# Expert rows weighted at eviction and scattered by addition into a sum in DRAM, in a two-FFN, one-attention block

## The chip, the core and the metric

The kernel runs on one core of a Trainium2 chip. The engines are PE (TensorE, matrix multiplications into PSUM), DVE (VectorE), ACT (ScalarE), POOL (GpSimd, which also issues indirect DMAs) and SP (SyncE, which issues most other DMAs). The metric is device time of one execution in microseconds (us), the median of three runs.

## The reference

```python
x = x + 0.5 * ffn(layernorm(x), router_w, w1, w2, bias)
x = x + attention(layernorm(x), wq, bq, wk, bk, wv, bv, wo, bo)
x = x + 0.5 * ffn(layernorm(x), router_w, w1, w2, bias)
```

x is 4 batches of 1024 tokens of 256 float32. The FFN is a mixture of 8 experts (256 to 1024 to 256, gelu between). Each token has a first and a second choice of expert, with the softmax of the router's logits as weights. For each choice every expert takes at most 512 tokens, in order; later ones are dropped:

```python
scores = softmax(xf @ router_w)
expert_weights, top_experts = top_k(scores, 2)
for k in range(2):
    y = dispatch(xf, top_experts[:, k], w1, w2, capacity=512)   # rows of dropped tokens are 0
    out = out + y * expert_weights[:, k][:, None]
return out + bias
```

Attention is causal, with 16 heads of 16 and rotary positions.

## The kernel before, in words

The order on every engine is written out by hand, with semaphores between the engines. X, all 4096 tokens, stays in SBUF as 4 batches of 8 tiles of 128 tokens. There are five stages.

1. **Routing of the first FFN**, batch by batch: statistics and normalisation on VectorE (`stats_dve`, `norm_dve`), logits and ranks on TensorE, choice and slot on VectorE (`choice_dve`, `slot_dve`). `slot_dve` gives each token and choice a row in `expert_rows` (DRAM), signals `route`, and then works out the weights, 0.5 times the softmax and zero where the token is dropped, into `WP`. `route_pool` scatters the normalised rows with 16 indirect DMAs per batch; each row carries its token's number as a 257th float. SP has filled `expert_rows` (16 DMAs) and `token_out` (8 DMAs, 8 MB) with zeros before, and loads the first expert's weights when both are done. GpSimd reports `sent` for the first two batches when their rows have landed; VectorE waits for that before it normalises the batch after next into the same buffer.
2. **First FFN**, 8 experts, seven of them in a loop and the last written out. Each expert e has two blocks, k = 0 and 1, for the 512 rows of first and second choices. A block is eight steps f of an up projection (`up`, 6 matmuls), gelu on ScalarE, a split into a high and a low part on VectorE (`HH`, `HL`), and a down projection two steps later (`down`, 12 matmuls into `Y`). At a block's end ScalarE evicts `Y` to `YS` (line 542) and GpSimd scatters `YS` with four indirect DMAs into `token_out`, at a row for each token and choice (`scatter_pool`, line 642); rows without a token go out of bounds (`NOWHERE`). `stored_pool` waits for the landing and frees `YS` for the next expert. Between its scatters GpSimd splits the next expert's weights (`split_low`) and adds the FFN bias to an eighth of X (`ffn_bias_pool`).
3. **Between them**, SP loads batch 0's rows of `token_out` into `G` and `A`, and VectorE adds them to X with the weights `WP` (`combine_dve`, `add_rows_dve`, line 688).
4. **Attention**, 4 batches of 48 steps, with TensorE, ScalarE and VectorE interleaved step by step; `side_dve` places the next batch's four `combine_dve` parts at steps 0, 1, 9 and 10, and the routing of the second FFN for the batch before. SP brings the rows in `G` (`y_sync`).
5. **Second FFN and the end.** Like stage 2. SP then loads all 4096 rows of the first choices (`GF0`) while the last block runs, and VectorE adds them (`first_rows_dve`, between the casts of the last block). When the last scatters have landed, SP loads the second choices (`GF1`), VectorE adds them batch by batch, and ScalarE's queue stores X to the output.

The lines that set the end and the wait between the batches:

```python
            for c, rows in enumerate((GF0, GF1)):                       # SP, line 1300
                sp.wait_ge(ff[1][f"y_out{c}"], Y_OUT)
                for b in range(NB):
                    sp.dma_start(rows[b][:, :, :], y_rows(b, c)).then_inc(...)
                if b + 2 < NB:                                          # GpSimd, line 1485
                    for c in range(TOPK):
                        pool.wait_ge(rt[0][f"scattered{c}"], SCATTERED * (b + 1))
                    pool.sem_inc(rt[0]["sent"], 1)
```

## Time and profile before

| | us |
|---|---|
| median of 3 runs | 1802.43 (1799.41 to 1803.57) |
| the profiled execution | 1799.65 |
| its span, first to last instruction | 1797.8 |

| engine | busy us | share of the span | instructions |
|---|---|---|---|
| PE | 1501.5 | 84% | 10048 |
| DVE | 1118.6 | 62% | 2599 |
| ACT | 774.8 | 43% | 1634 |
| POOL | 652.6 | 36% | 621 |

A row of a timeline has the start in us from the span's start, the duration, the engine, the line of the kernel, the operation, what is written and what is read, and the count where rows are merged; in brackets the idle time of the engine just before, and what ended it. A row of the groups has busy us in total, the mean of one in ns, and the idle time before. SPq and ACTq are DMA issues on the queues of SyncE and ScalarE, and their duration is not the transfer's.

### The profile page before, as it was taken

How to read it: one execution, taken by the hardware profiler on the slowest of the kernel's cores; microseconds unless marked ns; L12 is line 12 of the kernel's file. 1: busy time of each engine (PE TensorE's matmuls, PEld its weight loads, DVE VectorE, ACT ScalarE, POOL GpSimd, SP SyncE). 2: the span in 40 equal slices, each digit the busy share in tenths (PEclk: the TensorE clock that was granted, in tenths of full speed). 3: DMA queues.
4: the chain of work that ended last, by engine and by line, in shares of the span. 5: the costliest groups of instructions: out<-in, count | busy, mean ns of one | idle time of the engine just before them, and what ended most of it. 6: DMA issues, size and time to landing. Idle time of an engine off the chain costs nothing. (4 is left out here: it accounts for less than half of the span.)

```text
span 1797.8 us, 31566 instructions
## 1 busy us (share of the span) xinstructions
PE 1501.5 (84%) x10048; PEld 1078.6 (60%) x10048; DVE 1118.6 (62%) x2599; ACT 774.8 (43%) x1634; POOL 652.6 (36%) x621
## 2 busy tenths in 40 slices
PE   2347999999964789989998998999964999999991
PEld 1336888888963235435544554453443889988881
DVE  5553445454536888879987998778544454555555
ACT  1112444444412165665564556556632444444430
POOL 1573445555533303401341234030033444444541
PEclk9999999999986689999998999999985999999996
DMA  9824222222021311222122312121014222222226
GB/s 326 285 94 132 88 93 92 93 93 89 27 84 60 116 59 55 86 66 84 55 77 71 91 51 80 58 86 50 2 47 152 65 80 76 91 90 93 93 78 232
DMA packets 127899, 168.19 MB, mean 94 GB/s; under 512 B 15557, under 2 KB 112399, under 8 KB 126720
## 3 DMA queue, kind: packets, MB, share of 16 engines
q1 hardware_dynamic: 111344, 130.52, 23.1%
q0 software_dynamic: 12288, 32.14, 5.1%
q10 hardware_dynamic: 4160, 4.19, 0.7%
q8 instruction: 56, 0.92, 0.2%
q14 instruction: 51, 0.42, 0.1%
HBM read 100.70 MB, written 67.60 MB: 94 GB/s over the span
## 5 line engine op out<-in xcount | busy, mean ns | idle before, releaser
L969 ACT ACTIVATE PR<-bank 128x512 f32<-128x512 f32 (+3 forms) x768 | 350.0, 491 | 221.8 <-PE bank L959 170.8
L909 DVE TENSOR_REDUCE MX<-bank 128x1 f32<-128x512 f32 (+3 forms) x608 | 365.6, 654 | 71.3 <-PE bank L898 44.7
L565 DVE CAST HH<-GE 128x512 fp32r<-128x512 f32 x256 | 138.3, 540 | 350.6 <-ACT GE L528 349.8
L497 PE MATMUL bank<-W2H,HH 128*128 128x256 f32 x1024 | 288.0, 281 | 10.9 <-DVE HL L567 10.8
L528 ACT ACTIVATE GE<-bank 128x512 f32<-128x512 f32 x256 | 151.8, 598 | 325.9 <-PE bank L484 311.5
L497 PE MATMUL bank<-W2H,HL 128*128 128x256 f32 x1024 | 285.7, 279 | 0.0
L497 PE MATMUL bank<-W2L,HH 128*128 128x256 f32 x1024 | 285.7, 279 | 0.0
L956 PE MATMUL bank<-STQ,STK 99*128 99x512 bf16 (+3 forms) x768 | 250.3, 338 | 21.1 <-ACT PR L969 12.9
L894 PE MATMUL bank<-STK,STQ 96*128 96x512 bf16 (+3 forms) x768 | 237.8, 347 | 20.4 <-DVE MX L909 15.1
L642 POOL DMA_INDIRECT token_out<-YS,GOAL x128 | 129.1, 1009 | 346.1 <-ACT YS L542 313.3
L497 PEld LDWEIGHTS bank<-W2H,HH 128*128 128x128 f32 x1024 | 192.2, 188 | 25.3 <-issue 12.8
L497 PEld LDWEIGHTS bank<-W2H,HL 128*128 128x128 f32 x1024 | 192.7, 188 | 7.2
L497 PEld LDWEIGHTS bank<-W2L,HH 128*128 128x128 f32 x1024 | 194.1, 190 | 0.0
L567 DVE TENSOR_TENSOR HL<-GE,HH 128x512 fp32r<-128x512 f32 x256 | 180.2, 704 | 8.8
L894 PEld LDWEIGHTS bank<-STK,STQ 96*128 96x128 bf16 x768 | 68.6, 100 | 173.8 <-DVE MX L909 102.6
L420 POOL DMA_INDIRECT expert_rows<-XN,SLT x96 | 96.7, 1007 | 201.1 <-DVE SLT L399 159.9
L984 PE MATMUL bank<-PR,V 128*32 128x512 f32 (+3 forms) x1536 | 168.3, 511 | 0.5 <-ACT PR L969 0.5
L484 PE MATMUL bank<-XEH,W1H 128*128 128x512 f32 x512 | 163.9, 402 | 3.4 <-DVE XEL L469 3.4
L484 PE MATMUL bank<-XEL,W1H 128*128 128x512 f32 x512 | 161.1, 396 | 0.0
L484 PE MATMUL bank<-XEH,W1L 128*128 128x512 f32 x512 | 160.3, 395 | 0.0
L956 PEld LDWEIGHTS bank<-STQ,STK 99*128 99x128 bf16 x768 | 76.2, 100 | 115.7 <-ACT PR L969 66.4
L589 POOL TENSOR_TENSOR W2L<-WRAW,W2H 128x256 fp32r<-128x256 f32 x112 | 107.4, 959 | 72.4 <-ACT W2H L517 72.3
(140 smaller groups left out, 2299.3 us busy)
## 6 DMA issues: line engine op xcount, KB each, us to landing
WRAW<-in_L_ffn_w_dram SPq DMA_DIRECT2D x32, 1024.0 KB, 8.3
XR<-expert_rows SPq DMA_DIRECT2D x32, 514.0 KB, 4.5
qk_parts<-PT SPq DMA_DIRECT2D x32, 384.0 KB, 2.7
STQ<-qk_parts SPq DMA_DIRECT2D x192, 64.0 KB, 2.2
STK<-qk_parts SPq DMA_DIRECT2D x192, 64.0 KB, 2.2
expert_rows<-G SPq DMA_DIRECT2D x16, 514.0 KB, 9.2
token_out<-G SPq DMA_DIRECT2D x8, 1024.0 KB, 14.7
G<-token_out SPq DMA_DIRECT2D x8, 1024.0 KB, 5.5
```

What stands on the lines that cost most here:

```text
L484: ins = nc.tensor.matmul(UP[f % 4][:, :], w[:, d, cols], a[k][:, d, :], start=(i == 0), stop=(i == len(ops) - 1))
L497: ins = nc.tensor.matmul(o, h[:, f % 4, rows], w[:, f, :], start=(f == 0 and t % 2 == 0 and i == 0), stop=(f == NF - 1 and i == 2), skip_g ...
L528: nc.scalar.activation(GE[:, f % 2, :], UP[f % 4][:, :], ACT.Gelu_apprx_tanh).then_inc(s["gelu"], 1)
L565: nc.vector.tensor_copy(HH[:, f % 4, :], GE[:, f % 2, :]).then_inc(s["h_hi"], 1)
L567: nc.vector.tensor_tensor(HL[:, f % 4, :], GE[:, f % 2, :], HH[:, f % 4, :].bitcast(F32), ALU.subtract).then_inc(s["h_lo"], 1)
L589: ops.tensor_tensor(W2L[:, f, :], WRAW2[:, f, :], W2H[:, f, :].bitcast(F32), ALU.subtract).then_inc(s["w2_lo"], 1)
L642: nc.gpsimd.indirect_dma_start(out=yt[:, :], out_offset=bass.IndirectOffsetOnAxis(ap=GOAL[:, k, t:t + 1], axis=0), in_=YS[k][:, t, :], in_ ...
L894: ins = nc.tensor.matmul(o[:, k, :], STQ[g % 2][0:STACK, h, q * P:q * P + P], STK[g % 2][0:STACK, h, c * C:c * C + cols], start=(k == 0), ...
L909: nc.vector.tensor_reduce(rows, o, AX.X, ALU.max).then_inc(at["mx_red"], 1)
L956: ins = nc.tensor.matmul(STB[n % 2][:, 0:cols], STK[g % 2][0:ROWS, h, j * P:j * P + P], STQ[g % 2][0:ROWS, h, q0:q0 + cols], start=True, s ...
L969: nc.scalar.activation(PR[:, n % (2 * GH), 0:cols], STB[n % 2][:, 0:cols], ACT.Exp, scale=SCORE_SCALE).then_inc(at["exp"], 1)
L984: ins = nc.tensor.matmul(PVB[32 * h:32 * h + 32, off:C], V[:, j, (g * GH + h) * VW:(g * GH + h) * VW + 32], PR[:, (step * GH + h) % (2 * G ...
```

## The change

`token_out` goes, and with it the filling, the gathering and `add_rows_dve`. In its place stands a sum per FFN in DRAM, `token_sum0` and `token_sum1`, with 4096 rows and 512 spare ones for rows without a token (the spare rows alone are filled with zeros).

- **Weights travel with the rows.** `slot_dve` writes 0.5 times the two weights into columns 257 and 258 of the normalised rows, and signals `route` after that, not before. `numbers_dve` copies the weights of an expert's rows to `WS`.
- **Weighted eviction.** `block_act` evicts with four ACTIVATEs of 256 columns, each with a column of `WS` as scale, in place of two of 512.
- **The sum starts as X plus bias.** In the first FFN VectorE adds the bias to all of X while it waits for the first rows (`start_dve`), and SP stores X to the sum, four DMAs of 1 MB. In the second FFN GpSimd adds it, four instructions per batch (`start_pool`), at step 28 of the next batch's attention, and SP stores each batch.
- **Scatter by addition.** `scatter_pool` scatters `YS` with `compute_op=ALU.add`. The waits of `stored_pool` stand as before, and keep two additions to one row apart.
- **After the first FFN** SP loads X back from the sum, batch by batch; nothing is added on VectorE, in attention neither.
- **At the end** SP copies `token_sum1` to the output (four DMAs, DRAM to DRAM) once all experts but the last are in it. For each block of the last expert GpSimd gathers the rows that it will add to (`last_pool`; the second block's from the output, after the first block's have landed there), VectorE adds the weighted result straight from PSUM (`last_dve`), and GpSimd scatters the rows to the output.

```diff
-        xe = nc.dram_tensor("expert_rows", [SLOTS, D + 1], F32, kind="Internal").ap()
-        yt = nc.dram_tensor("token_out", [TOPK * TOK, D], F32, kind="Internal").ap()
+        xe = nc.dram_tensor("expert_rows", [SLOTS, DR], F32, kind="Internal").ap()
+        acc = [nc.dram_tensor(f"token_sum{n}", [TOK + CAP, D], F32, kind="Internal").ap() for n in range(2)]
...
-            nc.vector.tensor_scalar(slt[:, :], flat, float(SLOTS), None, ALU.add).then_inc(s["route"], 1)
+            nc.vector.tensor_scalar(slt[:, :], flat, float(SLOTS), None, ALU.add)
...
-                ins = nc.vector.tensor_tensor(WV_[:, c, :], EW[:, c, :], RS[:, :], ALU.mult)
-            k.add(ins)
-            k.sync()
-            nc.vector.scalar_tensor_tensor(WP[:, bass.ds(b, 1), :].rearrange("p o n -> p (o n)"),
-                                           WV_[:, :, :].rearrange("p k t -> p (k t)"), 0.5,
-                                           OK[:, :, :].rearrange("p k t -> p (k t)"), ALU.mult, ALU.mult)
+                ins = nc.vector.scalar_tensor_tensor(xn[:, :, D + 1 + c], EW[:, c, :], 0.5, RS[:, :], ALU.mult, ALU.mult)
+            ins.then_inc(s["route"], 1)
...
+            for b in range(NB) if ph == 0 else (NB - 1,):
+                start_sync(sp, ph, b)
...
-            for i in range(2):
-                nc.scalar.activation(YS[k][:, 2 * i:2 * i + 2, :], Y[i][:, :].rearrange("p (t n) -> p t n", t=2),
-                                     ACT.Copy).then_inc(s["y_evac"], 1)
+            for t in range(NS):
+                ins = nc.scalar.activation(YS[k][:, t, :], Y[t // 2][:, (t % 2) * D:(t % 2 + 1) * D], ACT.Copy,
+                                           scale=WS[:, k, t:t + 1])
+                if t % 2 == 1:
+                    ins.then_inc(s["y_evac"], 1)
...
+        def last_dve(dve, k):
+
+            s = ff[1]
+            dve.wait_ge(s["down"], 4 + 2 * NF * (NE - 1) + NF * (k + 1))
+            dve.wait_ge(last["rows"], 16 * NS * (k + 1))
+            for t in range(NS):
+                ins = nc.vector.scalar_tensor_tensor(LASTR[k][:, t, :], Y[t // 2][:, (t % 2) * D:(t % 2 + 1) * D], WS[:, k, t:t + 1],
+                                                     LASTR[k][:, t, :], ALU.mult, ALU.add)
+                ins.then_inc(last["added"], 1)
+                if k == 0 and t % 2 == 1:
+                    dve.wait_ge(last["added"], t + 1)
+                    dve.sem_inc(s["y_evac"], 1)
...
-                    out=yt[:, :], out_offset=bass.IndirectOffsetOnAxis(ap=GOAL[:, k, t:t + 1], axis=0),
-                    in_=YS[k][:, t, :], in_offset=None, bounds_check=SLOTS - 1, oob_is_err=False,
+                    out=acc[ph][:, :], out_offset=bass.IndirectOffsetOnAxis(ap=GOAL[:, k, t:t + 1], axis=0),
+                    in_=YS[k][:, t, :], in_offset=None, bounds_check=TOK + CAP - 1, oob_is_err=True, compute_op=ALU.add,
...
+        def last_pool(pool, k):
+
+            pool.wait_ge(ff[1]["goal"], 2 * (NE - 1) + k + 1)
+            table, n = (out_rows, TOK) if k else (acc[1][:, :], TOK + CAP)
+            for t in range(NS):
+                nc.gpsimd.indirect_dma_start(
+                    out=LASTR[k][:, t, :], out_offset=None, in_=table,
+                    in_offset=bass.IndirectOffsetOnAxis(ap=GOAL[:, k, t:t + 1], axis=0),
+                    bounds_check=n - 1, oob_is_err=False,
+                ).then_inc(last["rows"], 16)
+            pool.wait_ge(last["copied"], 16 * NB)
+            for t in range(NS):
+                pool.wait_ge(last["added"], NS * k + t + 1)
+                nc.gpsimd.indirect_dma_start(
+                    out=out_rows, out_offset=bass.IndirectOffsetOnAxis(ap=GOAL[:, k, t:t + 1], axis=0),
+                    in_=LASTR[k][:, t, :], in_offset=None, bounds_check=TOK - 1, oob_is_err=False,
+                ).then_inc(out_done if k else last["first"], 16)
+            pool.wait_ge(out_done if k else last["first"], 16 * NS)
...
             with pool.Fori(0, NE - 1) as e:
...
-                ffn_bias_pool(s, e)
...
-            ffn_bias_pool(s, NE - 1)
...
             if pre and step == 11:
-                gate(dve, cb[0]["link"], 2 * (b + 2))
+                back_dve(dve, b + 1)
...
+                if prev and step == 28:
+                    start_pool(pool, b - 1)
...
-            for i in range(SLOTS // SEQ):
-                sp.dma_start(yt[i * SEQ:(i + 1) * SEQ, :].rearrange("(p r) d -> p (r d)", p=P),
-                             zeros).then_inc(su["y_filled"], 16)
-            sp.wait_ge(su["filled"], FILLED)
-            sp.wait_ge(su["y_filled"], Y_FILLED)
...
-            for c, rows in enumerate((GF0, GF1)):
-                sp.wait_ge(ff[1][f"y_out{c}"], Y_OUT)
-                for b in range(NB):
-                    sp.dma_start(rows[b][:, :, :], y_rows(b, c)).then_inc(cb[1][f"in{b}"] if c else x_in[b], 16)
+            for k in range(TOPK):
+                sp.wait_ge(ff[1][f"y_out{k}"], Y_OUT - 16 * NS)
+            for b in range(NB):
+                sp.dma_start(out_rows[b * SEQ:(b + 1) * SEQ, :].rearrange("(p r) d -> p (r d)", p=P),
+                             acc[1][b * SEQ:(b + 1) * SEQ, :].rearrange("(p r) d -> p (r d)", p=P)).then_inc(last["copied"], 16)
```

The order of the instructions at three places. First GpSimd at the end of the second FFN's loop and after it, before the change (`W2L`, `YS`, `X` are SBUF tiles; the row of scatters in the loop stands for the second block):

```order
L642 DMA token_out<-YS,GOAL 8192x256 x4
L655 ISA
L655 TENSOR_TENSOR X<-X,FB 128x1024
L661 REGISTER_ALU
L661 COMPARE_AND_BRANCH
L655 TENSOR_TENSOR X<-X,FB 128x1024
L642 DMA token_out<-YS,GOAL 8192x256 x8
L117 UNCONDITIONAL_BRANCH
```

and now:

```order
L647 DMA token_sum<-YS,GOAL 4608x256 x4
L699 REGISTER_ALU
L699 COMPARE_AND_BRANCH
L657 DMA LASTR<-token_sum,GOAL 128x256 x4
L665 DMA out_dram<-LASTR,GOAL 4096x256 x4
L657 DMA LASTR<-out_dram,GOAL 128x256 x4
L665 DMA out_dram<-LASTR,GOAL 4096x256 x4
L119 UNCONDITIONAL_BRANCH
```

The two bias additions are gone, and the last expert's eight scatters have become two rounds of four gathers and four scatters.

Second, VectorE from the last steps of the first FFN to the first transposes of attention, before:

```order
L565 CAST HH<-GE 128x512
L567 TENSOR_TENSOR HL<-GE,HH 128x512
L1419 MEMSET CARRY 128x16
L688 SCALAR_TENSOR_TENSOR X<-G,WP,X 128x256 x8
L688 SCALAR_TENSOR_TENSOR X<-A,WP,X 128x256 x8
L270 BN_STATS BST<-X 128x6 x8
L274 BN_AGGR MV<-BST 128x2 x8
```

and now:

```order
L563 CAST HH<-GE 128x512
L565 TENSOR_TENSOR HL<-GE,HH 128x512
L1431 MEMSET CARRY 128x16
L266 BN_STATS BST<-X 128x6 x8
L270 BN_AGGR MV<-BST 128x2 x8
L278 TENSOR_SCALAR XN<-X,MV,RSTD 128x256 x8
```

The sixteen weighted additions are gone from between the FFN and the statistics.

Third, SP from the loads of X to the loop of the first FFN, before:

```order
L1266 DMA X<-in_L_attn_x_dram 128x8x256 x4
L1271 DMA expert_rows<-G 128x1028 x16
L1273 DMA token_out<-G 128x2048 x8
L432 DMA WRAW<-in_L_ffn_w_dram 128x2x1024
L433 DMA WRAW<-in_L_ffn_w_dram 128x8x256
L437 DMA XR<-expert_rows 128x4x257 x2
L444 UNCONDITIONAL_BRANCH
```

and now:

```order
L1285 DMA X<-in_L_attn_x_dram 128x8x256 x4
L1289 DMA expert_rows<-ZERO 128x1036 x16
L1291 DMA token_sum<-ZERO 128x1024 x2
L424 DMA WRAW<-in_L_ffn_w_dram 128x2x1024
L425 DMA WRAW<-in_L_ffn_w_dram 128x8x256
L429 DMA XR<-expert_rows 128x4x259 x2
L693 DMA token_sum<-X 128x8x256 x4
L438 UNCONDITIONAL_BRANCH
```

Eight fills of 1 MB have become two of 0.5 MB, and four stores of 1 MB stand between the first expert's rows and the loop, which begins with the second expert's weights.

## Rows read from the trace of the kernel before

**Rows 1.** Windows, expert, attention: us, PE PEld DVE ACT POOL busy, clock, DMA, GB/s

```profile
172.00:219.30 47.30, 46.62 (x310) 42.29 (x309) 23.28 (x42) 20.20 (x41) 23.43 (x25) 1.00 0.27 89
600.00:1335.00 735.00, 666.16 (x4811) 328.98 (x4811) 582.61 (x1316) 421.60 (x922) 181.01 (x138) 0.95 0.22 67
```

**Rows 2.** Timeline, last expert but one and last: GpSimd, VectorE, ScalarE

```profile
1719.01 0.97 POOL L642 DMA_INDIRECT token_out<-YS,GOAL  x1 [0.30 <-issue]
...
1729.35 0.16 DVE L558 TENSOR_SCALAR GOAL<-ROWM 128x4 uint32<-128x4 f32 x1
...
1712.86 1.07 ACT L542 ACTIVATE YS<-bank 128x512 f32<-128x512 f32 x2
1735.77 1.09 ACT L542 ACTIVATE YS<-bank 128x512 f32<-128x512 f32 x2 [3.51 <-PE bank L497]
```

**Rows 3.** Timeline of the end, engine by engine

```profile
1759.95 6.42 DVE L688 SCALAR_TENSOR_TENSOR X<-GF,WP,X 128x256 f32<-128x256 f32 x16
1761.78 1.09 ACT L542 ACTIVATE YS<-bank 128x512 f32<-128x512 f32 x2 [6.04 <-PE bank L497]
1763.73 3.48 POOL L642 DMA_INDIRECT token_out<-YS,GOAL  x1 [21.17 <-ACT YS L542]
```

**Rows 4.** Timeline of routing: GpSimd and VectorE

```profile
74.09 0.97 POOL L420 DMA_INDIRECT expert_rows<-XN,SLT  x1 [0.30 <-issue]
...
82.60 0.17 DVE L280 COPY XN<-KC 128x8 f32<-128x8 f32 x1 [8.30 <-POOLq L1488]
...
102.89 0.97 POOL L420 DMA_INDIRECT expert_rows<-A,SLT  x1 [0.30 <-issue]
...
106.01 0.17 DVE L280 COPY A<-KC 128x8 f32<-128x8 f32 x1 [1.15 <-POOLq L1488]
...
127.20 0.17 DVE L399 TENSOR_SCALAR SLT<-SL 128x16 uint32<-128x16 f32 x1
...
128.05 0.17 DVE L410 SCALAR_TENSOR_TENSOR WP<-WV_,OK 128x16 f32<-128x16 f32 x1
```

**Rows 5.** Timeline, VectorE, from the first FFN to attention

```profile
541.28 3.25 DVE L688 SCALAR_TENSOR_TENSOR X<-G,WP,X 128x256 f32<-128x256 f32 x8 [18.56 <-DMA ROPE<-in_rope_tables_dram]
...
548.03 2.71 DVE L270 BATCH_NORM_STATS2 BST<-X 128x6 f32<-128x256 f32 x8
```

**Rows 6.** Attention (600 to 1335): a group of VectorE and a wait of TensorE

```profile
L688 DVE SCALAR_TENSOR_TENSOR X<-G,WP,X 128x256 f32 (+1 forms) x48 | 19.9, 476 | 0.0
...
PE bank L894 <- DVE MX L909: 15.1, 25, 1.5
```

**Rows 7.** Groups by line, and TensorE's wait for VectorE in the FFNs (us, times, longest)

```profile
L642 POOL DMA_INDIRECT token_out<-YS,GOAL x128 | 129.1, 1009 | 346.1 <-ACT YS L542 313.3 <-issue 31.9
L517 ACT ACTIVATE W2H<-WRAW 128x256 fp32r<-128x256 f32 x128 | 52.6, 411 | 29.7 <-PE bank L497 29.7
L542 ACT ACTIVATE YS<-bank 128x512 f32<-128x512 f32 x64 | 34.5, 591 | 67.9 <-PE bank L497 67.9
L727 ACT ACTIVATE QB<-bank,BQK 128x512 f32<-128x512 f32 x32 | 21.9, 684 | 40.7 <-PE bank L712 40.7
...
L655 POOL TENSOR_TENSOR X<-X,FB 128x1024 f32 (+1 forms) x16 | 38.5, 2415 | 0.1
...
PE bank L497 <- DVE HL L567: 10.8, 15, 1.2
```

**Rows 8.** DMA issues: line, count, KB each, median us from issue to landing

```profile
WRAW<-in_L_ffn_w_dram SPq DMA_DIRECT2D x32, 1024.0 KB, 8.3
...
X<-in_L_attn_x_dram SPq DMA_DIRECT2D x4, 1024.0 KB, 12.1
...
token_out<-YS,GOAL POOLq DMA_INDIRECT x128, 2.4
```

**Rows 9.** Timeline, first expert's first block: SyncE's issue of weights, ScalarE's eviction

```profile
151.39 0.39 SPq L432 DMA_DIRECT2D WRAW<-in_L_ffn_w_dram  x1
...
174.41 1.08 ACT L542 ACTIVATE YS<-bank 128x512 f32<-128x512 f32 x2 [3.72 <-PE bank L497]
```

More of the change, by code:

```diff
@@ L245, in build @@
         ff = [sems(f"ffn{n}", "w_in xe_in0 xe_in1 w1_hi w2_hi w1_lo w2_lo xe_tp xe_hi xe_lo "
-                              "up gelu h_hi h_lo down y_evac y_out0 y_out1 y_free0 y_free1 goal_link goal biased") for n in range(2)]
-        cb = [sems("comb0", "in0 in1 link"), sems("comb1", "in0 in1 in2 in3 link")]
+                              "up gelu h_hi h_lo down y_evac y_out0 y_out1 y_free0 y_free1 goal_link goal biased begun") for n in range(2)]
+        x_back, last = [sem(f"x_back{b}") for b in range(2)], sems("last", "copied rows added first")
         at = sems("att", "rope_in const qkv qb swap cos sin rot p1 low p2 p3 parts_out0 parts_out1 parts_out2 v_ps vn v stk_in00 stk_in01 stk_in10 stk_in11 "
@@ L517, in w2_hi, with block_act @@
             nc.scalar.activation(W2H[:, f, :], WRAW2[:, f, :], ACT.Copy).then_inc(s["w2_hi"], 1)
-        def block_act(act, s, e, k, last):
+        def block_act(act, s, e, k, last, ends=False):
             n8 = 2 * NF * e + NF * k
@@ new lines, in start_pool, with start_sync @@
+        def start_pool(pool, b):
+            pool.wait_ge(ln["r1"]["xn"], TPB * (b + 1))
+            for t in range(0, TPB, 2):
+                rows = X[:, bass.ds(b * TPB + t, 2), :]
+                ins = nc.gpsimd.tensor_tensor(rows, rows, FB[:, :].unsqueeze(1).to_broadcast([P, 2, D]), ALU.add)
+            ins.then_inc(ff[1]["biased"], 1)
+        def start_sync(sp, ph, b):
+            sp.wait_ge(ff[ph]["biased"], b + 1)
+            rows = acc[ph][bass.ds(b * SEQ, SEQ), :].rearrange("(t p) d -> p t d", p=P)
+            sp.dma_start(rows, xb(b)).then_inc(ff[ph]["begun"], 16)
@@ L685, in add_rows_dve @@
[L685 to L701 removed]
+            if ph:
+                for k in range(TOPK):
+                    last_pool(pool, k)
+                return
@@ new lines, in ffn_pool, with back_sync, back_dve @@
+            scatter_pool(pool, ph, NE - 1, 0)
+            stored_pool(pool, s, NE - 1, 0)
+            scatter_pool(pool, ph, NE - 1, 1)
+        Y_OUT = 16 * NS * NE
+        def back_sync(sp, b):
+            rows = acc[0][b * SEQ:(b + 1) * SEQ, :].rearrange("(t p) d -> p t d", p=P)
+            sp.dma_start(xb(b), rows).then_inc(x_back[min(b, 1)], 16)
+        def back_dve(dve, b):
+            if isinstance(b, int) and b == 0:
+                dve.wait_ge(x_back[0], 16)
+            else:
+                dve.wait_ge(x_back[1], 16 * (NB - 1))
@@ L1369, in _ @@
             ffn_act(act, 1)
-            for b in range(NB):
-                act.wait_ge(cb[1]["link"], NB + b + 1)
-                act.dma_start(out_tiles[b], xb(b)).then_inc(out_done, 16)
         @block.vector
@@ L1420, in _ @@
             dve.wait_ge(at["rope_in"], 16)
-            dve.wait_ge(ff[0]["biased"], NE)
-            for part in range(4):
-                combine_dve(dve, 0, part, A)
-            gate(dve, cb[0]["link"], 2)
+            back_dve(dve, 0)
             stats_dve(dve, ln["att"], 0)
```

155 lines of the change are left out of this document (57 added, 98 removed).

## The prediction

> **What bounds the kernel now.** I read, in this order, the windows of the two FFN stages and of attention, the timeline of the last two experts engine by engine, the timelines of the three places where stages meet (routing, first FFN to attention, attention to second FFN), and last the groups by line and the waits of TensorE, to price single instructions. In one expert of the first FFN, TensorE is busy for 46.62 of 47.30 us, GpSimd for 23.43, ScalarE for 20.20 [rows 1]. So inside an FFN stage only what TensorE waits for counts. In attention TensorE is busy 666 of 735 us and VectorE 583 [rows 1]: TensorE leads and VectorE is close behind. The rest of the time is at the seams: routing chained through GpSimd, a gather of rows between FFN and attention, and the end, where 36 us pass between the last eviction at 1761.78 [rows 3] and the end of the span.
>
> **The change part by part.** The sum is made against the profiled execution, 1799.65 us, of which the span is 1797.8; the median of the three runs is 2.8 us above it.
>
> *Routing.* The eight 1 MB fills of `token_out` go. They hold the DMA queues while the first batch's rows are scattered: the last of its scatters starts at 74.09, and VectorE's copy that waits for their landing starts at 82.60, 8.5 us later; for the next batch, with quiet queues, the same two stand at 102.89 and 106.01, 3.1 us apart [rows 4]. GpSimd itself waits in the same place before the next batch's scatters, and each later batch hangs on the one before. The difference, 5.4 us, is gained. Against it, `route` is now signalled after the four weight instructions, 0.7 us later (127.20 plus 0.17, against 128.05) [rows 4], on the chain for the first batch and the last: 1.4. The four bias additions on VectorE fall into its wait for the expert's rows and I cost them at 0.3, for slowing GpSimd's scatters beside them. Gain **3.7 us**, between 2.0 and 5.4.
>
> *The X stores* (4 MB) sit on SP's queue ahead of the second expert's weights. Four X loads of the same size land 12.1 us after issue in the median [rows 8]; that pushes these weights, issued at 151.39 [rows 9], to about 163, plus 8.3 for themselves [rows 8], and ScalarE asks for them after the eviction of the first block, at 175.49 [rows 9]. Cover 4 us; nothing is charged. If it were gone, its excess would be paid once.
>
> *Each eviction* becomes four ACTIVATEs of 256 columns with a scale in place of two of 512. Two of 512 take 1.09 us together [rows 2]. Four of 256 at 411 ns, overlapping as those do by 0.09, take 1.37; a per-partition operand adds 93 ns to each (684 against 591) and makes it 1.74 [rows 7]. So an eviction grows by 0.28 to 0.65 us. TensorE pays only where it waits for the following gelu, cast and subtraction: 15 such waits, 10.8 us in all [rows 7], of which I take 14 as the steps from one expert to the next. The steps within an expert have about half a microsecond of slack. I take 0.5 for each of 14: **7 us lost**, between 3.5 and 8.7. The two extra small VectorE instructions per block hang on no wait.
>
> *The scatters themselves* become additions. No row shows one. A plain one occupies GpSimd 1.01 us in the mean [rows 7], lands after 2.4 [rows 8] and has a whole block, 23 us, before anyone asks for it; inside the loops the addition costs nothing as long as that cover holds. It is exposed once, after the first FFN: from below 0 (like the plain scatter), from above 5 us (the contended landing against the quiet one [rows 4]); I take 1.5, near the plain scatter, since the queues are quiet there.
>
> *Between first FFN and attention* the gather of `token_out` becomes one load of X; ROPE follows it on the queue as before, and 541.28, when both are there, stays. The sixteen weighted additions from 541.28 to 548.03 go [rows 5]: 6.75. Less 0.5 for the last eviction and 1.5 for the landing: **4.75 us gained**, between 1.1 and 6.5.
>
> *Attention.* VectorE loses 48 additions, 19.9 us [rows 6]. TensorE waits for its maxima 15.1 us in all [rows 6], and these additions stand in that stream. GpSimd, busy 181 of 735 us there [rows 1], gets four bias additions of 512 columns per batch; at half of 2.42 for 1024 [rows 7] that is some 5 us a batch, which the idle time hides. I take **4 us gained**, a fifth of the additions' time; the ends are 12 gained (most of the waits) and 3 lost (under a microsecond in each of four batches, where the bias holds back a rotation that ScalarE waits for).
>
> *Attention to second FFN.* `route` later by 0.7: **0.7 us lost**. The bias additions on GpSimd come behind the scatters and are covered by the first block.
>
> *The end.* Now: eviction at 1761.78, scatters from 1763.73 [rows 3], then their landing, the gathers of the second choices, the additions and the stores until 1797.8. After: the 4 MB copy from the sum to the output starts when the scatters of the last expert but one have landed: 1719.01 plus 2.4, so about 1722 [rows 2]. One direction would take 12 us [rows 8]; read and written in DRAM I bound it by 12 and 25 and take 18. Meanwhile the list for the first block is ready at 1729.35 [rows 2]; four gathers at a pitch of 1.27 land 6.2 us after the first starts, at 1735.8, just as that block ends (its eviction now starts at 1735.77). Beside the copy they come later, by 0 to 5 us (the contended landing again); I take 2.5 and let TensorE lose all of it, as `y_evac` and VectorE's next cast stand behind that addition. A regular block is 22.9 us (1712.86 to 1735.77 [rows 2]); the present last one takes 26.0 because additions are interleaved with its casts, and these go. So the last block ends at 1735.8 + 22.9 + 2.5 = 1761.2. Then one addition from PSUM (0.48), 0.9 for GpSimd to start (as from eviction to scatter now), three pitches of 1.27, 2.4 for landing, 0.5 to close: 1769.3. **28.5 us gained**, between 22 and 31.
>
> The first scatter at the end now takes 3.48 us, while VectorE adds rows whose two inputs are both in SBUF [rows 3]; I charge the new ones with 1, since their additions read PSUM. If PSUM did not matter, the sum would be 2.5 us higher. The Trainium skill, SBUF — State Buffer, "Who interferes with whom", says that a VectorE instruction with at most one SBUF input leaves GpSimd alone; by that rule the sum stays.
>
> Landing of the added scatter, once more: the rows give only the bounds 0 and 5 us. The Trainium skill, Collectives: The Full Stack, "The bandwidth ceiling: the fold count and why AG ≠ RS ≠ AR", says that an addition in a DMA needs two source reads where a copy needs one. By that, doubling 2.4 is an estimate of 2.4 more in place of 1.5, and the sum would be 0.9 us higher; no run here shows it yet.
>
> Sum: −3.7 + 7 − 4.75 − 4 + 0.7 − 28.5 = −33.25, so 1766.4 against 1799.65. The runs lie above that execution by 2.8 in the median; I put the forecast half of that higher, at **1768 us**. All ends taken together give 1749 to 1787.
>
> **The rivals.**
> - *GpSimd becomes the bound (slower).* If an added scatter needs longer to issue than a plain one, GpSimd fills up. Of 47.3 us per expert it is busy 23.4 [rows 1]; one bias addition of 2.4 [rows 7] goes, and the 0.30 before each of eight scatters [rows 2] are not in it, 2.4 too, so 23.9 are free for eight scatters: each may grow by 3.0 us from 1.0. Past that every microsecond costs 8 us per expert, 112 us over the 14 looped experts. The gain of 33 is used up at 4.3 us per scatter; at 5.0 the time would be about 1882. For it: no row shows this form's price. Against it: the list of rows and the bytes are those of the plain scatter.
> - *The copy holds the end.* After the copy, GpSimd must scatter (6.5 us) and gather again (6.5) before the last addition: rows ready at 1735 plus the copy's time, against 1761. From 26 us of copying on it decides; with 40 the time is about 1782. For it: a copy with both ends in DRAM has no row. Against: 4 MB one way needs less than half of that.
> - *No gain in attention and full price elsewhere:* the bias additions on GpSimd delay rotations, VectorE's relief falls where TensorE did not wait, evictions cost 8.7. About 1780.
> - *The end is bounded by something else and nothing moves:* would need the gather, additions and stores at the end to be replaced by as long a chain; 1797 to 1806.
>
> **How the numbers follow.** Forecast 0.70, copy 0.11, no gain in attention 0.09, GpSimd bound 0.07, nothing moves 0.03. The range 1752 to 1786 leaves out the outer ends of the forecast, the GpSimd case and the unmoved one, about 2 in 10. About 0.2%, 3.6 us, is what a measurement of this kernel can tell from no change. All cases but two are faster by more: faster 0.90, same 0.03, slower 0.07.
>
> **What would show it.** Right: the second batch's scatters start about 4 us earlier; stats of the first attention batch begin near 541 rather than 548 on the old scale; TensorE's waits for HL grow from 10.8 to about 18 us; the copy is done before the last block ends; some 8 us from the last matmul to the end. Wrong: added scatters of more than 2 us on GpSimd, TensorE idle inside the blocks, a copy that ends after 1748 on the old scale, or TensorE waiting for VectorE at the start of the last block for more than 5 us.

## The result and the profile after

The changed kernel took 1794.12 us (median of 15 runs, 1785.35 to 1801.43) against 1802.07 for the kernel before beside it: ratio 0.9963, interval 0.9946 to 0.9979. It is faster by 0.4%, where the prediction said 1768 us and a range up to 1786. The profiled execution took 1794.92 us with a span of 1793.1.

To see where the rest stayed I cut both profiles at the same instructions: evictions on ScalarE and the statistics ahead of and behind attention. Of before, beside [rows 2, 5, 9]:

```profile
525.02 1.08 ACT L542 ACTIVATE YS<-bank 128x512 f32<-128x512 f32 x2 [3.51 <-PE bank L497]
...
1332.74 2.71 DVE L270 BATCH_NORM_STATS2 BST<-X 128x6 f32<-128x256 f32 x8
...
1407.13 1.08 ACT L542 ACTIVATE YS<-bank 128x512 f32<-128x512 f32 x2 [3.72 <-PE bank L497]
```

and of after, the same cuts:

```profile
172.06 1.57 ACT L538 ACTIVATE YS<-bank,WS 128x256 f32<-128x256 f32 x4 [3.80 <-PE bank L491]
...
531.37 1.57 ACT L538 ACTIVATE YS<-bank,WS 128x256 f32<-128x256 f32 x4 [3.72 <-PE bank L491]
...
551.98 2.71 DVE L266 BATCH_NORM_STATS2 BST<-X 128x6 f32<-128x256 f32 x8 [23.12 <-DMA ROPE<-in_rope_tables_dram]
...
1339.37 2.71 DVE L266 BATCH_NORM_STATS2 BST<-X 128x6 f32<-128x256 f32 x8 [0.15 <-DVE X L1053]
...
1414.65 1.57 ACT L538 ACTIVATE YS<-bank,WS 128x256 f32<-128x256 f32 x4 [3.80 <-PE bank L491]
...
1728.17 1.55 ACT L538 ACTIVATE YS<-bank,WS 128x256 f32<-128x256 f32 x4
```

| stretch | before, us | after, us | change | forecast |
|---|---|---|---|---|
| start to first eviction | 174.41 | 172.06 | −2.35 | −3.7 |
| first FFN, to its last eviction | 350.61 | 359.31 | +8.70 | +3.5 |
| to attention's first statistics | 23.01 | 20.61 | −2.40 | −4.75 |
| attention, to the last batch's statistics | 784.71 | 787.39 | +2.68 | −4 |
| to the second FFN's first eviction | 74.39 | 75.28 | +0.89 | +0.7 |
| 13 blocks, to the last looped eviction | 305.73 | 313.52 | +7.79 | +3.0 |
| to the end of the span | 84.94 | 64.93 | −20.01 | −28.0 |

(The forecast's 7 us for evictions are spread here by transitions; the last of them lies in the last line.) The signs were right nearly everywhere, but the forecast is missed by 10 us inside the experts' blocks, by 8 at the end and by 6.7 in attention. One expert of the first FFN in two windows, cut at its evictions (columns as in [rows 1]), of before and then of after:

```profile
174.41:197.66 23.25, 23.25 (x155) 21.21 (x154) 11.22 (x21) 12.08 (x28) 14.95 (x17) 1.00 0.07 24
197.66:221.27 23.61, 22.93 (x153) 20.66 (x152) 12.05 (x21) 8.12 (x14) 8.48 (x9) 1.00 0.48 156
...
172.06:195.81 23.75, 23.75 (x155) 21.57 (x154) 14.92 (x23) 12.46 (x30) 17.64 (x18) 1.00 0.27 50
195.81:220.36 24.55, 23.51 (x153) 21.10 (x152) 10.57 (x23) 8.61 (x16) 8.74 (x7) 1.00 0.53 150
```

In the first window of each kernel TensorE is busy from end to end and its clock is full, yet the block takes 23.75 us after the change, where before the same blocks took 23.25 or 23.45. So TensorE itself is slower there; no wait accounts for it. In the second, TensorE waits for 1.04 us (24.55 less 23.51) where it waited for 0.68 before. GpSimd is busy 26.38 of 48.30 us and bounds nothing.

The end of the changed kernel, on each engine's timeline (SyncE's copy, GpSimd's gathers, VectorE's additions, TensorE's next step, GpSimd's last scatters):

```profile
1740.37 2.54 SPq L1317 DMA_DIRECT2D out_dram<-token_sum  x4
...
1744.13 1.09 POOL L657 DMA_INDIRECT LASTR<-token_sum,GOAL  x1 [6.07 <-DVE GOAL L556]
...
1756.77 0.88 DVE L634 SCALAR_TENSOR_TENSOR LASTR<-bank,WS,LASTR 128x256 f32<-128x256 f32 x2 [7.96 <-DMA LASTR<-token_sum,GOAL]
...
1760.26 0.58 PE L491 MATMUL bank<-W2H,HH 128*128 128x256 f32 x1 [4.76 <-DVE HL L565]
...
1786.31 0.98 POOL L665 DMA_INDIRECT out_dram<-LASTR,GOAL  x1 [0.30 <-issue]
```

VectorE had the gathered rows 12.6 us after the first gather started, not 9; the gathers ran beside the copy, and without it took 7.3 (end_order, below). TensorE waited 4.76 us. It then ran at half clock for some microseconds, as the windows around that wait show (columns as above; the clock is the third from the right):

```profile
1755.00:1760.00 5.00, 0.50 (x3) 0.06 (x1) 2.82 (x6) 0.00 (x0) 1.55 (x2) 0.81 0.20 79
1760.00:1765.00 5.00, 4.74 (x17) 4.34 (x18) 2.71 (x5) 0.60 (x1) 2.42 (x3) 0.51 0.11 42
1765.00:1770.00 5.00, 5.00 (x35) 4.58 (x34) 2.17 (x4) 1.20 (x2) 0.00 (x0) 1.00 0.00 2
```

And the line of the program's end shows what follows the last scatters' landing, a DRAIN on GpSimd (kind, count, shortest/median/longest ns, first and last start):

```profile
L119 POOLq DRAIN  x1: 4150/4150/4150, 1788.7 to 1788.7; - x1
```

In routing, the timeline of VectorE and GpSimd after the last batch's slots:

```profile
126.75 1.03 POOL L412 DMA_INDIRECT expert_rows<-A,SLT  x1 [0.30 <-issue]
126.87 8.88 DVE L678 TENSOR_TENSOR X<-X,FB 128x2048 f32<-128x2048 f32 x4
128.09 1.90 POOL L412 DMA_INDIRECT expert_rows<-A,SLT  x1 [0.30 <-issue]
...
134.70 1.90 POOL L412 DMA_INDIRECT expert_rows<-A,SLT  x1 [0.30 <-issue]
136.90 0.97 POOL L412 DMA_INDIRECT expert_rows<-A,SLT  x1 [0.30 <-issue]
```

While VectorE adds the bias, four scatters take 1.90 us in place of 0.97, and the first expert's rows wait for them. The Trainium skill, SBUF — State Buffer, "Who interferes with whom", says that a VectorE instruction with two SBUF inputs contends with a GpSimd instruction that reads SBUF. The trace agrees with it: each of the four scatters, which read their list `SLT` there, takes 0.93 us longer.

### The profile page after: what moved, and what is told of

The parts are those of the page before. It is cut to its first block and busy times, and to the rows that moved or that the text cites. A ratio compares the mean times of both kernels' runs of the same rounds, so it can differ in the third digit from the quotient of the medians.

```text
span 1793.1 us, 31511 instructions
## 1 busy us (share of the span) xinstructions
PE 1516.4 (85%) x10048; PEld 1088.7 (61%) x10048; DVE 1112.8 (62%) x2539; ACT 786.2 (44%) x1690; POOL 722.0 (40%) x629
## 5 line engine op out<-in xcount | busy, mean ns | idle before, releaser
L647 POOL DMA_INDIRECT token_sum<-YS,GOAL x120 | 203.2, 1693 | 318.7 <-ACT YS L538 268.9
L563 DVE CAST HH<-GE 128x512 fp32r<-128x512 f32 x256 | 117.4, 459 | 330.7 <-ACT GE L522 327.7
L491 PE MATMUL bank<-W2H,HH 128*128 128x256 f32 x1024 | 291.5, 285 | 17.5 <-DVE HL L565 17.5
L491 PE MATMUL bank<-W2L,HH 128*128 128x256 f32 x1024 | 290.5, 284 | 0.0
L491 PE MATMUL bank<-W2H,HL 128*128 128x256 f32 x1024 | 289.6, 283 | 0.0
L565 DVE TENSOR_TENSOR HL<-GE,HH 128x512 fp32r<-128x512 f32 x256 | 189.3, 740 | 8.8
```

The costliest lines, as they stand in the source:

```text
L491: ins = nc.tensor.matmul(o, h[:, f % 4, rows], w[:, f, :], start=(f == 0 and t % 2 == 0 and i == 0), stop=(f == NF - 1 and i == 2), skip_g ...
L563: nc.vector.tensor_copy(HH[:, f % 4, :], GE[:, f % 2, :]).then_inc(s["h_hi"], 1)
L565: nc.vector.tensor_tensor(HL[:, f % 4, :], GE[:, f % 2, :], HH[:, f % 4, :].bitcast(F32), ALU.subtract).then_inc(s["h_lo"], 1)
L647: nc.gpsimd.indirect_dma_start(out=acc[ph][:, :], out_offset=bass.IndirectOffsetOnAxis(ap=GOAL[:, k, t:t + 1], axis=0), in_=YS[k][:, t, :] ...
```

## Experiments

Ratios are to the kernel before, run on the same chip; a run without one was executed once, for its profile, and its stretches are read and not its total. A stretch of one profile has a spread of its own: the first eviction stands between 170.34 and 173.92 us in the twelve profiles with the changed routing as it is, and between 172.39 and 178.00 in the five with the old one.

**Where TensorE's pace went, first try: alignment.** An unused tile in front of the FFN tiles:

```diff
+        PAD = sb("PAD", [P, 8], F32)
         WRAW1 = sb("WRAW1", [P, DH, FFN], F32, fctx)
```

> The changed kernel with an unused tile of 32 bytes per partition in front of the FFN tiles, so that the weights, HH, HL and YS start 32 bytes above a multiple of 64 again, as they did before the change (in the changed kernel they start on a multiple). Theory A (the address sets TensorE's pace): between first and second eviction of a looped expert 23.3 us again in place of 23.75, some 0.45 us less in each of 32 blocks, so about 15 us less than 1794: near 1779, ratio to the kernel before 0.987. Rival B (the slower pace comes from the added scatters or the scaled evictions): 23.75 stays, 1794 plus or minus 3, ratio 0.996.

> The kernel before with the same 32 bytes, so that its FFN tiles start on a multiple of 64 bytes. Theory A: its block grows from 23.25 to about 23.7 us, and the time from 1802 to about 1817, ratio 1.008. Rival B: no change, ratio 1.000 within 0.002.

Measured: blocks of 23.75 and 24.55 us still (0.9949, 0.9928 to 0.9970), and 23.16 to 23.26 in the kernel before (1.0004, 0.9988 to 1.0019). Theory A fell.

**Eviction and addition.** One run with the old eviction (line 542 of before in place of the four scaled ones), one without `compute_op=ALU.add`:

> The changed kernel with the eviction of before: two ACTIVATEs of 512 columns without a scale (the experts' weights are left out of the result). Two theories on the 1.2 us by which every looped expert grew (47.1 to 48.3). Theory A (the longer eviction: it costs 0.4 at the wait and leaves TensorE in a slower pace, 2.83 us a step in place of 2.76 to 2.81, for the rest of the block): 47.1 us an expert again, first FFN from first to last eviction 350.6 in place of 359.3, the same in the second, 16 us gained, 1778, ratio 0.987. Theory B (the added scatters or VectorE's new small operations set the pace): only the wait's part comes back, 47.9 an expert, 5 to 6 us gained, 1788, ratio 0.993.

> The changed kernel with its loop's scatters without compute_op, so that they overwrite (the sum is left out: a token keeps its last expert alone). It prices the addition in the DMA. Theory A of the eviction: experts stay at 48.3 us, 1794 within 2. Theory B (the added scatters slow TensorE's pace): 47.5 or less an expert, 1778 to 1785. Either way a scatter occupies GpSimd 1.0 us in place of 1.55 to 2.07, and the gap from the last eviction of the first FFN to attention's statistics, 20.6 us, shortens by about 2.3 (four scatters by 0.58) and whatever the landing of an addition takes more.

With the old eviction the second block of an expert took 24.05 in place of 24.55 and the first stayed at 23.75; 0.9932 (0.9908 to 0.9956). So the eviction costs 0.5 us at each looped transition, as the prediction had it, 6 us in all, and nothing of the pace. Without the addition the blocks stayed at 23.75 and 24.55 (0.9925, 0.9906 to 0.9944). What it did give back lies outside the blocks: 16.70 us from last eviction to statistics between the first FFN and attention, in place of 20.61, and 62.68 us at the end, in place of 64.93. GpSimd's group and the landing (counted from the start of the issue), changed kernel first, then without addition:

```profile
L647 POOL DMA_INDIRECT token_sum<-YS,GOAL x120 | 203.2, 1693 | 318.7 <-ACT YS L538 268.9 <-issue 49.8
...
token_sum<-YS,GOAL POOLq DMA_INDIRECT x120, 4.3
```

```profile
L647 POOL DMA_INDIRECT token_sum<-YS,GOAL x120 | 119.8, 998 | 358.4 <-ACT YS L538 322.5 <-issue 35.9
...
token_sum<-YS,GOAL POOLq DMA_INDIRECT x120, 2.4
```

An addition occupies GpSimd 0.7 us longer, and lands 1.9 later from the start of its issue; that contains the 0.7. The Trainium skill, Collectives: The Full Stack, "The bandwidth ceiling: the fold count and why AG ≠ RS ≠ AR", says of a ReduceScatter that its addition needs two source reads, and the estimate from it was 2.4 more. 1.9 is not far from that, but no run shows that a second read is the reason.

At the end the addition delays the copy, which waits for the last four looped scatters. SyncE's copy and TensorE's wait without the addition:

```profile
1721.63 1.55 ACT L538 ACTIVATE YS<-bank,WS 128x256 f32<-128x256 f32 x4
...
1730.40 2.54 SPq L1317 DMA_DIRECT2D out_dram<-token_sum  x4
...
1751.21 0.39 PE L491 MATMUL bank<-W2H,HH 128*128 128x256 f32 x1 [2.25 <-DVE HL L565]
```

The copy starts 8.8 us behind the last looped eviction, in place of 12.2, and is further ahead of the gathers. TensorE waits 2.25 us, not 4.76, and its granted clock stays at 1.00 in the windows around that wait (1745 to 1760), where it fell to 0.51 with the addition. Its last matmul ends 48.3 us behind that eviction, in place of 52.8. Of these 4.5 us a longer close took 2.3 back (the DRAIN 6.61 us in place of 4.15); why it is longer there stays open.

**The place of the tiles.** The remaining differences inside a block are addresses. The change widened XR's rows from 257 to 259 floats, and moved everything by 3936 bytes and more.

```diff
+        PAD = sb("PAD", [P, 984], F32)          # before_shift; [P, 1064] in after_shift
         WRAW1 = sb("WRAW1", [P, DH, FFN], F32, fctx)
```
```diff
-        XR = [sb(f"XR{k}", [P, NS, D + 1], F32, fctx) for k in range(TOPK)]
+        XR = [sb(f"XR{k}", [P, NS, D + 3], F32, fctx) for k in range(TOPK)]
```

> The kernel before with 3936 unused bytes per partition in front of its FFN tiles, so that the weights stand at the very addresses that they have in the changed kernel (GE, HH and HL 64 bytes below). It asks why TensorE's pace in the blocks is 2.83 us a step after the change, and 2.76 or 2.81 before, which neither the eviction nor the addition explains. Theory A (the place of the tiles in SBUF, above the 32 bytes moved so far): first block of an expert 23.75 us in place of 23.25 to 23.45. Rival B (the place does not matter): 23.15 to 23.45 as before.

> The changed kernel with 4256 unused bytes in front of its FFN tiles, so that the weights stand 8192 bytes above their place in the kernel before, and GE, HH and HL 8256 above. Theory A (place within 8 KB): first block 23.25 to 23.45 us in place of 23.75, the first FFN from first to last eviction near 355 in place of 359.3. Rival B: 23.75 and 359.3.

> The kernel before with rows of 259 floats in XR (two unused), as the change has them: the transposes read with that row pitch, and all tiles behind XR stand 64 bytes further from the weights. Theory C (XR's pitch, or the distance of XEH, HH and HL from the weights): first block 23.75 us in place of 23.25 to 23.45. Rival B: 23.15 to 23.45 as before.

Both shifts changed nothing (23.14 to 23.25 in nearly all first blocks; 23.75). The kernel before with wider rows took the slow pace on: 23.74 to 23.76 and 24.05 to 24.08, just the blocks of the changed kernel with the old eviction, and 1809 us against 1800 in one execution of each. Wider rows also move all tiles behind XR by 64 bytes, so I moved those alone, with an unused tile behind XR:

```diff
         XR = [sb(f"XR{k}", [P, NS, DR], F32, fctx) for k in range(TOPK)]
+        PAD = sb("PAD", [P, 16], F32, fctx)
```

> The kernel before, rows of 257 floats in XR as ever, with 64 unused bytes between XR and XEH: it moves XEH, XEL, GE, HH, HL and YS by 64 bytes against the weights, as the wider rows did, without their pitch. Theory C1 (the distance between the weights W1H, W2H and the operands XEH, HH sets TensorE's pace): first block 23.75 us, second 24.05, as in the run with rows of 259. Theory C2 (the pitch of the transposed rows): 23.15 to 23.45 and 23.6 to 23.95 as before.

> The changed kernel with 64 unused bytes between XR and XEH; with them the weights and HH stand 64 bytes apart modulo 128, as before the change, and not 0. Theory C1: first block 23.25 to 23.45 in place of 23.75, the second 24.1 to 24.3 in place of 24.55, first FFN 353 to 354 in place of 359.3 from first to last eviction, and the same in the second: 10 us gained, 1784, ratio 0.991. Theory C2: 359.3, 1794, ratio 0.996.

> The changed kernel with 192 unused bytes between XR and XEH: HH stands 45376 bytes behind W2H, 64 modulo 256 as before the change (45120), where the changed kernel has 45184 and the run with 64 bytes had 45248. Theory C1 with a period of 256 bytes: blocks of 23.25 to 23.45 and 24.1 to 24.3 us, 353 from first to last eviction of the first FFN. Without that period: 23.66 to 23.75 and 24.44 to 24.55.

> The changed kernel with 128 unused bytes between XR and XEH: HH stands 45312 bytes behind W2H, 0 modulo 256, the fourth of the distances in steps of 64 (64 is fast, 128 slow, 192 nearly as slow). If 64 alone is fast: blocks of 23.66 or more and 24.4 or more. If 0 is fast as well: 23.25 to 23.45 and 24.0 to 24.1.

> The changed kernel with the 192 bytes behind XEL in place of before XEH: GE, HH and HL move against W2H, W2L as in after_dist192, XEH and XEL stay where the change put them. If the down projection's operands (HH and HL against W2H, W2L) set the pace: blocks of 23.25 to 23.45 and 24.0 to 24.1 us. If the up projection's (XEH, XEL against W1H, W1L): 23.75 and 24.55. If both: between.

| HH behind W2H, bytes modulo 256 | kernels | first block, us | second block, us |
|---|---|---|---|
| 64 | before; align_before, before_shift | 23.14 to 23.45 | 23.6 to 23.95 |
| 128 | before_xr, before_dist | 23.73 to 23.77 | 24.05 to 24.09 |
| 128 | after; align_after, after_shift | 23.73 to 23.76 | 24.53 to 24.57 |
| 192 | after_dist64 | 23.63 to 23.67 | 24.43 to 24.44 |
| 0 | after_dist128 | 23.63 to 23.65 | 24.51 to 24.52 |
| 64 | after_dist192 | 23.15 to 23.45 | 24.02 to 24.11 |
| 64, XEH and XEL as after | after_hh192 | 23.33 to 23.37 | 24.13 to 24.23 |

(The second blocks of the upper two lines have the old eviction.) The groups of down-projection matmuls over the same experts (210 to 480 us), of before, of before with 64 bytes, of after, and of after with 192 bytes:

```profile
L497 PE MATMUL bank<-W2H,HH 128*128 128x256 f32 x372 | 104.5, 281 | 3.2 <-DVE HL L567 3.2
```
```profile
L498 PE MATMUL bank<-W2H,HH 128*128 128x256 f32 x362 | 103.0, 285 | 2.8 <-DVE HL L568 2.8
```
```profile
L491 PE MATMUL bank<-W2H,HH 128*128 128x256 f32 x360 | 102.3, 284 | 5.2 <-DVE HL L565 5.2
```
```profile
L492 PE MATMUL bank<-W2H,HH 128*128 128x256 f32 x369 | 103.8, 281 | 5.5 <-DVE HL L566 5.5
```

The mean of one follows the distance, 281 against 284 and 285 ns, whichever kernel it is; 96 of them make a block. The ends of matmuls in a profile are modelled, so the starts are the firmer evidence. Over the same stretch, from the start of a step's twelve down-projection matmuls to the start of what follows (mean of the 56 or 57 steps without a wait):

| kernel | twelve of the down projection, ns | six of the up projection, ns |
|---|---|---|
| before | 1407 | 1400 |
| before_dist | 1443 | 1408 |
| after | 1443 | 1405 |
| after_hh192 | 1406 | 1404 |
| after_dist64 | 1423 | 1420 |

Eight steps at 36 ns are 0.29 us, most of the 0.3 to 0.5 us of a block. XR's pitch is cleared by before_dist, and the up projection's operands by after_hh192, which moved GE, HH, HL and YS alone. The line of 192 is another case: there both projections are slower, so HH's distance alone does not account for it. after_dist64, timed in 5 rounds, gave 0.9952 (0.9934 to 0.9969).

Of the single executions, after_dist192 took 1781.44 us, after_hh192 1781.72 and after_dist128 1793.39. before_dist took 1821.49, 19 us more than the median of the kernel before beside it: 10.7 of them are in the blocks, and 3.6 ahead of the first eviction and 6.5 in attention are not explained by any run.

**The bias additions.** Left out in the first FFN, or moved: batches 0 and 1 before VectorE's waits for `sent`, 2 and 3 behind `numbers_dve`, and in the second FFN the last batch from GpSimd to VectorE.

```diff
-            for b in range(NB):
-                nc.vector.tensor_tensor(xb(b), xb(b), FB[:, :].unsqueeze(1).to_broadcast([P, TPB, D]),
-                                        ALU.add).then_inc(ff[0]["biased"], 1)
+            dve.sem_inc(ff[0]["biased"], NB)
```
```diff
+                    start_dve(dve, 0, (b - 2,))
                     dve.wait_ge(rt[0]["sent"], b - 1)
```

> The changed kernel without the four bias additions of 128x2048 on VectorE in the first FFN (the first FFN's bias is left out of the result). Theory A (they hold GpSimd's scatters up, four of 1.90 us in place of 1.04 in the last batch, on the path of the first rows): the first eviction at 168.4 in place of 172.06, 3.7 us gained, 1790. Rival B (the first rows wait for the weights or the clock): first eviction at 172 still, 1794.

> The changed kernel with the bias additions at other places: in the first FFN batches 0 and 1 on VectorE before its two waits for landed scatters, batches 2 and 3 behind the first expert's row numbers; in the second FFN the last batch on VectorE in its wait for the first rows, not on GpSimd. Theory A (VectorE and GpSimd hold each other up): the four scatters of 1.90 us in the last batch's routing are 0.97 to 1.04 again, the first FFN's rows come 3.7 us earlier; the 5.58 us that a 4-column operation of VectorE took beside GpSimd's additions goes, and with it TensorE's wait of 4.8 us. Together 7 to 8 us: 1786, ratio 0.992. Rival B (these are not on the path, the clock and the landing decide): 1794 within 2, ratio 0.996.

Without the additions the four slow scatters were gone (0.97 to 1.04). The last scatter started at 142.52, where the profiles with the additions in place have 144.77 to 147.38, and the first eviction came at 169.35, 2.7 us earlier than in the change's own profile. The ratio, 0.9952 (0.9932 to 0.9971), is not told from the change's own. Moved, they gave nothing: first eviction 171.63, ratio 0.9951 (0.9931 to 0.9972). The timeline of batch 0 in that run shows why:

```profile
74.19 2.28 DVE L681 TENSOR_TENSOR X<-X,FB 128x2048 f32<-128x2048 f32 x1
...
75.25 2.08 POOL L412 DMA_INDIRECT expert_rows<-XN,SLT  x1 [0.30 <-issue]
```

The addition met that batch's last scatter, for whose landing VectorE then waits. In the second FFN the theory fell altogether: a 4-column operation of VectorE that had stood 5.58 us beside GpSimd's additions was short again, and the stretch shortened by 0.6 us only. The 4.8 us wait of TensorE that I had put there belongs to the end.

**The end.** First the copy behind the gathers, and the last wait on SP; then a version without the chain between the two blocks:

```diff
+            sp.wait_ge(last["rows"], 16 * NS)
             for b in range(NB):
                 sp.dma_start(out_rows[b * SEQ:(b + 1) * SEQ, :]...
```
```diff
                 for k in range(TOPK):
+                    last_rows(pool, k)      # gathers of both blocks, from acc[1]
+                for k in range(TOPK):
                     last_pool(pool, k)      # waits for the copy, scatters
```

> The changed kernel with two edits at the end: SP starts the copy to the output only when the first block's four gathers have landed, and the last wait for the scatters stands on SP, not on GpSimd. Theory A (the gathers land late because of the copy beside them, and TensorE loses 4.8 us waiting and over 2 us more at half clock): the gathers land about 6.5 us after the first starts and not 12.6, the 4.8 us wait goes to under 1, some 6 to 7 us gained; the copy of 16 us then ends behind the first block's additions and delays the first scatters, but the second gathers by less than 2 us. GpSimd's closing DRAIN starts 1.3 us earlier: 1 us gained. Together 1787, ratio 0.992. Rival B (the gathers are slow by themselves, since they read the rows just added to): they still take over 10 us, the wait stays, and the copy that starts later delays the end: 1795 to 1805.

> The changed kernel with another end: a token's two choices are different experts, so the last expert's two blocks hold different tokens, and the second block's four gathers can read the sum in DRAM as the first's do, right behind them, without waiting for the first block's scatters; the copy starts when the first four have landed. Theory A (the end of the run before was the chain copy, scatters, landing, gathers): copy done at the same place, 16 us after the first gathers, four scatters, the last block's additions right after its last matmul, four scatters, and 4.6 us of GpSimd's closing DRAIN: about 56 us from the last looped eviction to the end in place of 64.9, 9 us gained, 1785, ratio 0.991. Rival B (the copy is held up by the four additional gathers, or the DRAIN grows with what GpSimd has issued): 62 to 65.

> The end of end_rows together with 1984 unused bytes between XR and XEH, so that HH stands 47168 bytes behind W2H, 64 modulo 2048 as before the change. If the pace depends on that distance modulo 2048 or less: blocks of 23.25 to 23.45 and 24.1 to 24.3 us in place of 23.75 and 24.55, 10 us over both FFNs, on top of the 7 us that end_rows gains at the end: near 1776, ratio 0.986. If it does not: blocks as in the changed kernel, 1786, ratio 0.9935.

end_order took TensorE's wait away (no wait of TensorE is left in that stretch, and the first gathers were there 7.3 us after their start), yet the stretch only went from 64.93 to 64.00 us (0.9945, 0.9927 to 0.9964, not told from the change's own). The edit started the copy 11 us later, so the copy now held the first scatters, and the second gathers stood behind those:

```profile
1763.93 1.03 POOL L665 DMA_INDIRECT out_dram<-LASTR,GOAL  x1 [17.61 <-DMA out_dram<-token_sum]
...
1771.20 1.04 POOL L657 DMA_INDIRECT LASTR<-out_dram,GOAL  x1 [2.30 <-issue]
```

VectorE then waited 9.68 us for those rows. The 0.9 us come from the other edit, the last wait on SP: GpSimd's DRAIN started earlier and overlapped the last scatters.

```profile
L119 POOLq DRAIN  x1: 7993/7993/7993, 1780.6 to 1780.6; - x1
```

From the start of the last scatter, at 1783.03, to the end of the span it took 5.77 us, where the changed kernel needs 6.79. So the copy's place gained nothing on balance, and the wait on SP 1.0 us, about as expected. end_rows needs 57.77 us (0.9935, 0.9913 to 0.9957), and with 1984 bytes behind XR (64 modulo 256) **end_rows_dist ran in 1774.79 us, ratio 0.9861 (0.9836 to 0.9886)**, faster than both kernels: blocks of 23.33 to 23.45 and 24.02 to 24.11, and 56.62 us at the end. It differs from end_rows by the unused tile alone, and the two intervals lie apart, so the distance is shown in the time too. Its scatters at the end:

```profile
1752.78 1.03 POOL L671 DMA_INDIRECT out_dram<-LASTR,GOAL  x1 [12.96 <-DMA out_dram<-token_sum]
...
1759.27 0.97 POOL L671 DMA_INDIRECT out_dram<-LASTR,GOAL  x1 [1.54 <-DVE LASTR L638]
```

The second block's scatters now wait for VectorE's additions alone. Both runs have the last wait on GpSimd again; the 1.0 us of end_order were not tried together with them.

## Why the prediction was wrong

Direction and several mechanisms held; the size did not, 0.4% for a forecast of 1.9%. Between the two profiles 4.7 us were gained of 33.25. Step by step:

- *Inside the blocks*: evictions were forecast at 7 us and cost 6 (0.5 at 12 looped transitions). The step that failed is the sentence that stood for everything else in a block, that only what TensorE waits for counts there. Two floats more in each row of XR, in the diff but in none of the prediction's terms, moved HH and HL by 64 bytes against W2H and W2L and slowed TensorE's own pace: before_dist puts that alone at 5.8 us in the first FFN (350.61 to 356.42) and 4.9 over 13 blocks of the second. evict_plain, from the other side, is left with the same (356.34 and 310.56). This is the largest miss.
- *The end*: 28.5 forecast, 20.0 measured. Two terms were mis-sized. First, the addition was to be "exposed once, after the first FFN"; it is exposed here as well, since the copy waits for four of them. The copy (15.5 us, forecast 18) started 12.2 us behind the last looped eviction, where the prediction has 9.1, the gathers ran beside more of it, and TensorE lost 7 us (4.76 of waiting and over 2 at the lower clock), not 2.5. In scatter_plain the last matmul ends 48.3 us behind that eviction, as in the forecast; in the changed kernel 52.8. Second, where 0.5 us stood for the close, the DRAIN on GpSimd and what follows the landing took 4.6. The last eight scatters, behind additions that read PSUM, took 0.97 to 1.03 us, the 1 charged.
- *Between first FFN and attention*: 4.75 forecast, 2.4 measured. The longer issues on GpSimd stood at nothing and cost 1.7 (three at 1.86 us from start to start in place of 1.28). The landing cost 1.3 (3.75 us from the start of the last issue, in place of 2.42), near the 1.5 charged. From the eviction to the first scatter it took 1.2 us longer, not 0.5. "Inside the loops the addition costs nothing" held.
- *Routing*: 3.7 forecast, 2.35 measured, within the spread of single profiles. The landing gain came: VectorE's third copy, at 82.60 before [rows 4], stood at 77.28. The bias additions were charged 0.3 and took 0.93 from each of four scatters on the path.
- *Attention*: 4 us forecast, none found. TensorE's wait for the maxima is unchanged, against 15.1 in [rows 6]:

```profile
PE bank L915 <- DVE MX L930: 15.2, 22, 2.2
```

As far as these waits show, VectorE's relief fell where TensorE did not wait, as one rival had it. Single profiles can't tell more: this stretch lies between 780.8 and 788.6 us in all kernels with the changed code, and between 783.2 and 791.2 in those with the old, so the 2.7 us that it seems to have lost are not shown.
- *The rivals*: GpSimd was not the bound (1.69 us a scatter, where 4.3 would have decided). The copy did not hold the end of the changed kernel: it was done at 1755.90, before VectorE's additions; it held the end only in end_order, which started it later. The result lies between the no-gain case and the unmoved one, outside the range.
- *The signs*: none of those for "wrong" came clearly. Scatters took 1.69 us in the mean (15 of 120 just over 2), and TensorE waited 4.76 us at the last block where 5 was the mark. They watch waits, and the largest loss is in no wait. TensorE's waits for HL came to 17.5 us, near the 18 named as a sign of being right, but 4.76 of these are the wait at the end: that agreement is luck.

That the addresses relative to each other matter is shown; which hardware path makes it so is not, and 64 modulo 256 is shown for these operands only.

## What to carry to other kernels

When a change alters the size of any SBUF tile, compare the duration of the untouched matmuls behind it: here 64 bytes of displacement cost 10.7 us where the evictions cost 6, and an unused tile gave it back. Price a VectorE instruction with two SBUF inputs as a delay of the indirect DMAs beside it (0.93 us each here), and a bulk copy as a delay of the gathers beside it (12.6 us in place of 7.3), together with the clock that TensorE loses by waiting. When an operation gets longer, look for every place where something waits for it: the added scatters were hidden in the loops, and exposed at two seams. Removing one wait gains nothing if the edit lengthens the other chain by as much, as end_order did.

## What the runs showed of the hardware

- TensorE's down-projection matmuls (128x256, fp32r) have a mean of 280 or 281 ns with the two operands 64 bytes apart modulo 256 and 282 to 285 at 0, 128 and 192; a block of 96 of them, with 48 of the up projection, takes 23.14 to 23.45 or 23.63 to 23.77 us. The granted clock is 1.00 in both of the first blocks shown.
- GpSimd's closing DRAIN took 4.15 us in the changed kernel, begun after the last landing, and the span ended 6.79 us after the last scatter's start; begun before the last scatters, in end_order, it took 7.99, and the span ended 5.77 us after that start.
- A scatter with addition: 1.69 us of GpSimd and 4.3 from the start of its issue to landing, against 1.00 and 2.4.
- After a wait of 4.76 us the granted clock was 0.51 over the next 5 us, which is the lower of the two levels (1.2 GHz), and full again in the 5 after.
